# Four cross-attentions and a feed-forward on eight cores: a new plan with unsplit narrow products and values in tiles of the array

## The chip, the cores and the metric

One Trainium2 chip, all eight cores, one sequence of the batch of eight on each; the cores share nothing but the memory they read. The time is device microseconds of the slowest core in one launch.

## The reference

Each core has x (112 rows of 512) and a context (375 rows of 512). Four layers follow one another:

```python
# layers 0 and 1 (narrow): 32 heads of 16, in groups of 4 that share one of 8 key/value heads
q = x @ Wq + bq;  k = ctx @ Wk + bk;  v = ctx @ Wv + bv
x = layernorm(softmax(q k^T / 4 + mask) v @ Wo + bo + x) * gamma + beta
# layer 2 (gated): 16 heads of 32; a = layernorm(ctx) * gamma + beta
x = x + tanh(gate) * (softmax(mask(q k^T / sqrt(32))) v @ Wo.T),  q from x, k and v from a
# layer 3 (wide), twice, then a feed-forward: 16 heads of 128, one more key and value (bias_k, bias_v)
x = x + softmax(q k^T / sqrt(128)) v @ wo + bo,  q from layernorm(x), k and v from ctx
x = x + gelu(layernorm(x) @ w_fc1 + b_fc1) @ w_fc2 + b_fc2
```

All is float32. The context is the same for all layers, so keys and values don't wait for x. There is one weight matrix of 512 x 512 for each q, k, v and o of the narrow and gated layers (k and v of the narrow ones are 512 x 128), four for each of q, k, v, o in each wide attention, and eight for the feed-forward: some 49 MB in all, which every core reads.

## The kernel before, in words

**Products.** Where a product is large, both operands are split into a high and a low part of type float32r (w_h, w_l; ctx_h, ctx_l; xt_h, xt_l), and `product` (L865) adds three products: high x low, low x high, high x high. The rest are plain float32 products. A weight matrix, called a unit, is four chunks of 128 x 512. SP loads it into one of two `stage` buffers (L447); ScalarE (or GpSimd, `HIGH_ENGINE`) copies a chunk to w_h (L619), and VectorE (L1255) or GpSimd (L516) subtracts to get w_l. There are 41 units, so 164 pieces. The units' slots are a ring of three pairs w_h/w_l, five from the wide attentions on. The output matrices of the wide attentions are not split (`wo_raw`, two buffers).

**Phases.** The program is a list of steps (`STEPS`): p (opening), g0 and g1 (the narrow attentions, one step a head), b1 and b2 (the parts between), m (the gated attention, one step a head), b3, w0, b4, w1 (the wide ones) and f (the feed-forward). Every engine walks the same list in order. A narrow head is: score (L997), on VectorE the sum with the mask and the maximum (L1307), on ScalarE the exponential (L674), three transposes on PE (L1030), the high part of the turned probabilities on ScalarE (L690) and the low part on VectorE (L1330), and a third of the value product of the group of four heads before it (`weigh`, L1033: nine float32r products of 448 columns a group). The scores of the narrow heads take three stacked copies of high and low parts at once: PE stacks them with a picking matrix (`stack`, L960), which comes by DMA. For the gated heads twelve DMAs restack the keys into k_s2.

**Queries** take the turned rows of x as the stationary operand and the weights as the moving one (12 float32r products of 512 columns, L945 and L926); the result is rows, which ScalarE copies out (L644, L732) and four transposes turn (L957, L904) before bias and use. The first feed-forward matrix goes the same way (L1114, L1124).

**Fills.** Key, value and wide query products that wait for nothing of x are cut into parts of two products and laid into the steps by a table of counts (`amount` in `plan`, L54): K a head of keys, V a third of the values of four heads, q the queries of four heads, t their transposes, mk and mv gated keys and values, a the transposes of the normed context. Their results wait in banks A[0] and A[1] and are copied out by ScalarE (K, V) or VectorE. `plan` also puts the split pieces into steps, under caps (at most one a step in g0, g1 and m), and the order of SP's loads follows from the order of the units.

**Opening.** SP loads halves of the first unit and of the context, xT, wq and then the rest. PE computes keys, query rows, the second layer's keys and both layers' values ahead of the first score. VectorE takes `delta` (L1437, it needs `wide_v`) ahead of the loop over the steps.

## Time and profile before

| | us |
|---|---|
| median of 3 runs (469.15 to 471.2) | 469.51 |
| the profiled execution | 470.91 |
| its span, slowest core (7) | 469.1 |
| spans of the eight cores | 461.4 to 469.1 |
| PE busy (matmuls; weight loads 335.1) | 416.3 |
| VectorE busy | 280.0 |
| ScalarE busy | 246.5 |
| GpSimd busy | 164.8 |

The granted clock of TensorE is between 0.963 and 0.974 on all cores. 60.65 MB move, 129 GB/s in the mean. Stages are told apart by lines: the first score, the transposes of `spread` (L1087) that end a narrow attention, the scores of L1008 (gated) and L1019 (wide). Busy times are sums of spans in which an engine had at least one instruction running; the mean of a group is how long one lasts, and as products overlap it is longer than the distance from one start to the next.

### The profile page before, as it was taken

The page shows a single profiled execution, that of the slowest core. Times are in us where ns is not written, and L with a number is a line of the kernel's source. Part 1 is how long each engine was busy: PE and PEld are TensorE (multiplying, and loading weights), DVE is VectorE, ACT ScalarE, POOL GpSimd, SP SyncE. Part 2 cuts the span into 40 slices and gives each one's busy share as a digit, 9 for nine tenths or more (in the row PEclk, how much of TensorE's full clock was granted, in tenths as well). Part 3 has the DMA queues.
Part 4 walks back from the last instruction along what each step waited for, and adds up shares of the span by engine and source line. Part 5 has one row for each costly group of instructions (what it writes and reads, how often), then busy time and mean ns, then how long its engine had stood idle before and what let it go on. Part 6 is the DMA issues. An engine that isn't in the chain of part 4 may idle for free.

```text
span 469.1 us, 6814 instructions; the slowest of 8 cores (461.4 to 469.1 us)
## 1 busy us (share of the span) xinstructions
PE 416.3 (89%) x2244; PEld 335.1 (71%) x2244; DVE 280.0 (60%) x630; ACT 246.5 (53%) x610; POOL 164.8 (35%) x174
## 2 busy tenths in 40 slices
PE   2784999997999965998999999999999999997696
PEld 1574888775887845986777787877868888764475
DVE  5455989547894834987385663542477527453471
...
GB/s 178 247 235 88 1 136 46 3 181 147 90 2 2 3 242 170 147 235 90 90 180 182 236 217 214 52 147 179 91 89 180 252 168 147 123 92 179 0 89 21
DMA packets 10567, 60.65 MB, mean 129 GB/s; under 512 B 1522, under 2 KB 2559, under 8 KB 4516
## 3 DMA queue, kind: packets, MB, share of 16 engines
...
HBM read 57.65 MB, written 0.25 MB: 123 GB/s over the span
## 4 chain that ended last, share of the span: by engine, by line
PE 62%; DVE 11%; DMA 10%; ACT 7%; issue 4%; SPq 4%; POOL 2%; ACTq 0%; DVEq 0%
PE bank L926 16%; PE bank L869 13%; PE bank L923 11%; PE bank L1030 6%; PE bank L1081 5%; PE bank L1071 4%; DMA wide_v_b<-wide_v 4%; PE bank L1019 3%; DMA k_raw<-pick 3%; ACT probs L674 2%; SPq L496 2%; DMA wo_raw<-wo 2%; DVE probs L1307 2%; ACT w_h L619 2%; PE bank L997 2%
## 5 line engine op out<-in xcount | busy, mean ns | idle before, releaser
L516 POOL TENSOR_TENSOR w_l<-stage,w_h 128x512 fp32r<-128x512 f32 x86 | 117.4, 1373 | 203.1 <-ACT w_h L619 201.0
L619 ACT ACTIVATE w_h<-stage 128x512 fp32r<-128x512 f32 x139 | 78.2, 623 | 17.5 <-DMA stage<-w 8.8
L1255 DVE TENSOR_TENSOR w_l<-stage,w_h 128x512 fp32r<-128x512 f32 x78 | 64.0, 861 | 25.4 <-ACT w_h L619 25.2
L1030 PE MATMUL bank<-ident,probs 112*125 112x112 f32 (+1 forms) x336 | 57.5, 281 | 9.0 <-DVE probs L1318 3.8
L1030 PEld LDWEIGHTS bank<-ident,probs 112*125 112x125 f32 (+1 forms) x336 | 48.8, 181 | 23.0 <-ACT probs L674 9.9
L674 ACT ACTIVATE probs<-probs,neg_max 112x375 f32<-112x375 f32 x80 | 48.4, 605 | 16.4 <-DVE neg_max L1307 16.3
L1307 DVE CUSTOM_DVE_ANT_0 probs<-bank,mask_b 112x375 f32<-112x375 f32 x80 | 43.3, 544 | 15.9 <-PE bank L1008 8.1
L678 ACT ACTIVATE probs<-bank,neg_max 112x376 f32<-112x376 f32 x32 | 18.4, 575 | 45.8 <-DVE neg_max L1310 45.8
L1310 DVE TENSOR_REDUCE neg_max<-bank 112x1 f32<-112x376 f32 x32 | 17.3, 544 | 30.8 <-PE bank L1019 30.8
L1081 PE MATMUL bank<-wo_raw,o 128*112 128x512 f32 x64 | 32.6, 595 | 3.1 <-DMA wo_raw<-wo 2.7
L1330 DVE TENSOR_TENSOR pt_l<-bank,pt_h 125x336 fp32r<-125x336 f32 x64 | 32.2, 503 | 3.4 <-ACT pt_h L690 3.2
L997 PE MATMUL bank<-k_s,q_s 128*112 128x376 f32 x64 | 26.9, 425 | 6.9 <-DVE neg_max L1307 6.4
L923 PE MATMUL bank<-ctx_h,w_l 128*128 128x376 f32 x128 | 31.6, 358 | 0.3 <-DVE k_raw L1392 0.3
L690 ACT ACTIVATE pt_h<-bank 125x336 fp32r<-125x336 f32 x64 | 28.8, 450 | 5.9 <-PE bank L1030 4.9
L923 PE MATMUL bank<-ctx_l,w_h 128*128 128x376 f32 x128 | 31.6, 356 | 0.0
L742 ACT ACTIVATE v_raw<-bank 126x512 f32<-126x512 f32 x24 | 14.3, 598 | 32.8 <-PE bank L926 32.8
L923 PE MATMUL bank<-ctx_h,w_h 128*128 128x376 f32 x128 | 30.6, 350 | 0.0
L926 PE MATMUL bank<-w_h,ctx_l 128*126 128x512 f32 x96 | 29.5, 422 | 0.0
L926 PE MATMUL bank<-w_l,ctx_h 128*126 128x512 f32 x96 | 27.5, 405 | 0.0
L926 PE MATMUL bank<-w_h,ctx_h 128*126 128x512 f32 x96 | 27.2, 401 | 0.0
L1071 PEld LDWEIGHTS bank<-pt,v_raw 126*128 126x128 f32 x192 | 25.8, 191 | 1.7 <-issue 0.5
L1326 DVE COPY pt<-bank 126x336 f32<-126x336 f32 x32 | 16.1, 504 | 18.0 <-PE bank L1030 17.7
...
## 6 DMA issues: line engine op xcount, KB each, us to landing
...
```

The source lines that it names most:

```text
L516: pool.tensor_tensor(unit_parts(name)[1][:, c], raw, unit_parts(name)[0][:, c], ALU.subtract).then_inc(w_lo_pool, 1)
L619: act.activation(unit_parts(name)[0][:, c], stage[UNIT[name] % 2][:, c], ACT.Copy).then_inc(w_hi_scalar, 1)
L674: act.activation(p[:, 0:S], p[:, 0:S], ACT.Exp, bias=neg_max[:, G:G + 1], scale=-1.0, accum_out=row_sum[:, G:G + 1]).then_inc(exp_done, 1)
L869: last = pe.matmul(to, l, r, start=start and k == 0, stop=stop and k == len(terms) - 1)
L923: last = pe.matmul(b[:, 0:KEYS], wt[:, c, t * P:(t + 1) * P], cx[:, c, 0:KEYS], **flags)
L926: last = pe.matmul(b[0:n_rows, :], cx[:, c, t * n_rows:(t + 1) * n_rows], wt[:, c, :], **flags)
L997: pe.matmul(SB[G % 2][0:L, 0:KEYS], q_s[:, kv // 2, kv % 2, g * L:(g + 1) * L], k_s[:, kv // 2, :], start=True, stop=True).then_inc(s_read ...
L1030: last = pe.transpose(T[G % 2][0:n, c * L:(c + 1) * L], probs[:, G % 4, c * n:(c + 1) * n], ident[0:L, 0:L])
L1071: last = pe.matmul(weighed_bank(N)[:, 0:L], v_raw[:, t, head * P:(head + 1) * P], place(G)[:, t], start=t == 0, stop=t == 2)
L1081: pe.matmul(R[0:L, :], o3[:, N % 4], wo_raw[N // 4 % 2][:, h % 4, :], start=h == 0, stop=h == 15).then_inc(out3_done, 1)
L1255: vec.tensor_tensor(unit_parts(name)[1][:, c], stage[UNIT[name] % 2][:, c], unit_parts(name)[0][:, c], ALU.subtract).then_inc(w_lo_vector, 1)
L1307: vec.tensor_tensor_reduce(probs[:, G % 4, 0:S], SB[G % 2][0:L, 0:S], m[:], scale, FLT_MAX, ALU.add, ALU.min, neg_max[:, G:G + 1]).then_in ...
```

## The change

The plan is redone. Only keys and values of the wide attentions and the second feed-forward matrices stay split units (20 in place of 41, `UNITS`); the other 29 (`RAW`: all queries, narrow and gated keys, values and outputs, wide outputs, the first feed-forward matrices) are loaded into three (later four) `raw` buffers and used as plain float32. For queries and the first feed-forward matrix the weights are the stationary operand and the turned rows xt the moving one (`across`), so the result comes out turned: no copy of rows, no transposes. xt has no parts any more. The probabilities of the narrow and gated heads are copied out once, as float32, by ScalarE or VectorE in turn. `weigh` puts the four heads of a group on 32 output rows each; `weigh2` does so for four gated heads; the gated scores come in pairs on 32 rows of q and k each, from the keys as they are, without restacking. Narrow scores use 64 rows. All high parts are ScalarE's. GpSimd makes the picking matrix, from `ident`. In the opening PE does twelve products of `ident` with itself first, then queries and keys of the first layer; values, second keys, the parts of the context and `delta` move into steps of g0. Fills are laid by cost (`COST`, `ROOM`) in place of counts: g1, nearly empty before, gets one part in every step (15 mk and 17 V). SP's loads are one list, ordered by the step in which their buffer comes free. The number of fill parts by phase is, before and after: g0 24 and 27, b1 26 and 26, g1 2 and 32, b2 42 and 20, m 24 and 17, from b3 on 320 (144 V, 120 K, 48 q, 8 t) and 310 (126 V, 120 K, 64 q, of two products each). Split pieces in g0: 8 before (steps 8 to 15), 12 after (steps 2 to 13: K00, K01, V00).

```diff
-VAT = [0, 128, 240, 336, 416, 512, 624, 752]
-VW = VAT[-1] + 16
...
+VAT = [48 * (kv // 2) + 32 * (kv % 2) for kv in range(KVH)]
+VW = 48 * KVH // 2
...
+PARTS = {"K": 6, "V": 6, "q": 8, "mk": 4, "mv": 4, "a": 1}
+COST = {"K": 38, "V": 49, "q": 38, "mk": 63, "mv": 86, "a": 25}
+
+ROOM = {("g0", s): 40 for s in range(9, 32)}
+ROOM |= dict(zip([("b1", k) for k in range(4)], (150, 340, 110, 380)))
+ROOM |= {("g1", s): 40 for s in range(32)} | {("g1", 0): 80}
+ROOM |= dict(zip([("b2", k) for k in range(4)], (220, 460, 220, 420)))
+ROOM |= {("m", s): 40 for s in range(16)}
+ROOM |= dict(zip([("b3", k) for k in range(5)], (160, 380, 160, 620, 230)))
+ROOM |= {("w0", s): 350 for s in range(15)}
+ROOM |= dict(zip([("b4", k) for k in range(4)], (560, 160, 620, 240)))
+ROOM |= {("w1", s): 390 for s in range(13)}
...
+    def by_scalar(G):
+        return G % 3 == 1 if G < 64 else G < 80
...
         if G < 64:
-            return tuple(t[:, G // 4 % 2, :, G % 4 * L:(G % 4 + 1) * L] for t in (pt_h, pt_l))
+            return pt_g[:, G // 4 % 2, :, G % 4 * L:(G % 4 + 1) * L]
+        return ptm[:, G // 4 % 2, G % 4] if G < 80 else pt3[:, G % 2]
...
+        sp.dma_start(xt[:].rearrange("p c l -> p (c l)"), xT_in).then_inc(xT_landed, 16)
+        load_pieces(("wq", 0), 0, 2, wq_landed[0])
+        load_pieces(("wq", 0), 2, 4, wq_landed[1])
+        load_pieces(("wkv",), 0, 1, k0_landed)
         for half in range(2):
-            load_half(0, half)
             two = slice(2 * half, 2 * half + 2)
             sp.dma_start(ctx_raw[:, two, 0:S], ctxT_in[:, two]).then_inc(ctx_landed[half], 16)
...
+            if half == 0:
+                sp.dma_start(vecs[:], vec_in).then_inc(vec_landed, 16)
+        sp.dma_start(mask[:], mask_in).then_inc(mask_landed, 16)
+        load_pieces(("wkv",), 2, 4, values_landed)
         sp.dma_start(bv[:].rearrange("k i d -> k (i d)"), bv_in.broadcast_to([KT, 2 * P])).then_inc(bv_landed, 16)
-        sp.dma_start(mask[:], mask_in).then_inc(mask_landed, 16)
+        load_pieces(("wkv",), 1, 2, k1_landed)
+        load_split(UNITS[0])
+        sp.dma_start(nat, nat_in).then_inc(nat_landed, 16)
+        sp.dma_start(wide_v, wide_v_in.rearrange("h (k d) -> h k d", k=4)).then_inc(wide_v_landed, 16)
         sp.dma_start(gate[:], gate_in.broadcast_to([L, 1])).then_inc(gate_landed, 16)
-        load(2)
-        sp.wait_ge(pick_made, 1)
-        sp.dma_start(nat, nat_in).then_inc(nat_landed, 16)
-        sp.dma_start(mask_u8[:], mask2_in.broadcast_to([L, S])).then_inc(mask2_landed, 16)
+        load_split(UNITS[1])
...
+        def across(to, name, j, c):
+
+            return pe.matmul(to[:, j * L:(j + 1) * L], raw[SLOT[name]][:, j, c * P:(c + 1) * P], xt[:, c], start=c == 0, stop=c == DC - 1)
...
             for c in range(DC):
-                if i == 0:
-                    pe.wait_ge(ctx_lo, c + 1)
-                    chunk_made(("wkv",), c)
-                last = product(A[i][:, 0:KEYS], [(part_of(("wkv",), c, slice(i * P, i * P + P)), (ctx_h[:, c, 0:KEYS], ctx_l[:, c, 0:KEYS]))],
-                               start=c == 0, stop=c == DC - 1)
+                pe.wait_ge(ctx_landed[c // 2], 16)
+                last = pe.matmul(A[0][:, 0:KEYS], raw[SLOT["wkv",]][:, 0, c * P:(c + 1) * P], ctx_raw[:, c, 0:KEYS], start=c == 0, stop=c == DC - 1)
...
-            return product(T[t // 2][0:KT, t % 2 * 2 * P:(t % 2 + 1) * 2 * P],
-                           [((ctx_h[:, c, rows_t], ctx_l[:, c, rows_t]), part_of(("wkv",), c, slice(2 * P, 4 * P))) for c in range(DC)])
-
-        def query_rows(n, name):
-
-            for c in range(DC):
-                pe.wait_ge(xt_lo, 2 * n + 1 + c // 2)
-                chunk_made(name, c)
-                last = product(SB[0][0:L, :], [(rows_of(c), part_of(name, c, slice(0, D)))], start=c == 0, stop=c == DC - 1)
-            last.then_inc(rows_ready, 1)
-
-        def turn_queries(n, done):
...
+        def second_keys(c):
+            if c == 0:
+                pe.wait_ge(k1_landed, 16)
+                pe.wait_ge(stacked_scalar, 4)
+            last = pe.matmul(R[:, 0:KEYS], raw[SLOT["wkv",]][:, 1, c * P:(c + 1) * P], ctx_raw[:, c, 0:KEYS], start=c == 0, stop=c == DC - 1)
...
+        def values(t, first):
+
+            if t == 0 and first == 0:
+                pe.wait_ge(values_landed, 16)
+            for c in range(first, first + 2):
+                last = pe.matmul(A[t // 2][0:KT, t % 2 * 2 * P:(t % 2 + 1) * 2 * P], ctx_raw[:, c, t * KT:(t + 1) * KT],
+                                 raw[SLOT["wkv",]][:, 2 + c // 2, c % 2 * 2 * P:(c % 2 + 1) * 2 * P], start=c == 0, stop=c == DC - 1)
...
+        def gated_scores(G):
+
+            if G == 64:
+                pe.wait_ge(qm_made, 1)
+                pe.wait_ge(km_made, 4)
+            else:
+                pe.wait_ge(max_ready, G)
+            for h in (G - 64, G - 63):
+                t, j = divmod(h, 4)
+                rows_of = slice(32 * j, 32 * j + 32)
+                pe.matmul(SB[h % 2][0:L, 0:KEYS], qm[rows_of, t * L:(t + 1) * L], km[rows_of, t, :], start=True, stop=True).then_inc(s_ready, 1)
...
-                pe.matmul(SB[G % 2][0:L, 0:KEYS], q_s[:, kv // 2, kv % 2, g * L:(g + 1) * L], k_s[:, kv // 2, :],
-                          start=True, stop=True).then_inc(s_ready, 1)
...
-        def weigh(Q, c):
+        def weigh(Q):
 
...
-            win = slice(VAT[kv] - 16 * kv, VAT[kv] - 16 * kv + P)
-            last = product(O[:, 0:4 * L], [((v_h[:, c, win], v_l[:, c, win]), (pt_h[:, Q % 2, c, :], pt_l[:, Q % 2, c, :]))],
-                           start=kv == 0 and c == 0, stop=kv == KVH - 1 and c == 2)
...
+            pe.wait_ge(*turned_taken(max(G for G in range(4 * Q + 4) if by_scalar(G))))
+            pe.wait_ge(*turned_taken(max(G for G in range(4 * Q + 4) if not by_scalar(G))))
+            pe.wait_ge(v_made, Q + 1)
+            if kv == 0:
+                pe.wait_ge(stacked_vector, 4 * i + 4)
+            j, e = divmod(kv, 2)
+            win = slice(48 * j + 16 * e, 48 * j + 16 * e + 32)
+            for c in range(3):
+                for g in range(4):
+                    last = pe.matmul(O[32 * g:32 * g + 32, j * L:(j + 1) * L], v_g[:, c, win], pt_g[:, Q % 2, c, g * L:(g + 1) * L],
+                                     start=e == 0 and c == 0, stop=e == 1 and c == 2)
+            last.then_inc(o_ready, 1)
...
+        def weigh2(t):
...
+            for c in range(3):
+                for j in range(4):
+                    h = 4 * t + j
+                    last = pe.matmul((R if t == 3 else O)[32 * j:32 * j + 32, t * L:(t + 1) * L], vm[:, c, 32 * h:32 * h + 32], place(64 + h)[:, c],
+                                     start=c == 0, stop=c == 2)
+            last.then_inc(pv_ready, 1)
...
-        def output(name, parts, lo, count, done):
-
-            pe.wait_ge(lo, count)
-            for g in range(4):
-                chunk_made(name, g)
-                last = product(SB[0][0:L, :], [(tuple(o[:, g * L:(g + 1) * L] for o in parts), part_of(name, g, slice(0, D)))],
-                               start=g == 0, stop=g == 3)
+        def output(name, o, signal, count, done):
+
+            pe.wait_ge(signal, count)
+            pe.wait_ge(*raw_arrived(name))
+            for j in range(4):
+                last = pe.matmul(SB[0][0:L, :], o[:, j * L:(j + 1) * L], raw[SLOT[name]][:, j, :], start=j == 0, stop=j == 3)
...
-            for c in range(DC):
-                if u == 0:
-                    pe.wait_ge(xt_lo, 11 + c // 2)
-                chunk_made(("f1", u), c)
-                last = product(SB[u % 2][0:L, :], [(rows_of(c), part_of(("f1", u), c, slice(0, D)))], start=c == 0, stop=c == DC - 1)
+                pe.wait_ge(gelu_done, u - 1)
+            if u == 0:
+                rows_landed_in(5)
+            pe.wait_ge(*raw_arrived(("f1", u)))
+            for j in range(4):
+                for c in range(DC):
+                    last = across(SB[u % 2], ("f1", u), j, c)
             last.then_inc(f1_ready, 1)
...
+        for _ in range(12):
+            pe.matmul(T[0][:, 0:P], ident[:], ident[:], start=True, stop=True)
         for step in STEPS:
             phase, s = step
             if phase == "p":
                 if s == 0:
-                    keys(0)
+                    queries(0, ("wq", 0), q_ready)
                 elif s == 1:
-                    query_rows(0, ("wq", 0))
+                    first_keys()
+                elif s == 2:
+                    stack_queries(0)
+                else:
                     stack_keys(0)
...
+                    if i:
+                        fill(step, 0, 2)
+                    else:
+                        values(0, 0)
                     score(G + 2)
-                    fill(step, 2)
+                    if i:
+                        fill(step, 2)
+                    else:
+                        values(0, 2)
+                elif step in (("g0", 1), ("g0", 2), ("g0", 3), ("g0", 4)):
+                    values((s + 1) // 2, (1 - s % 2) * 2)
                 turn(G)
                 if s + 3 < NH:
                     score(G + 3)
-                if s >= 5 and s % 4:
-                    weigh(G // 4 - 1, s % 4 - 1)
+                if step == ("g0", 7):
+                    weigh(0)
+                elif s % 4 == 1 and s >= 5 and G >= 9:
+                    weigh(G // 4 - 1)
+                elif step in (("g0", 8), ("g0", 12), ("g0", 16), ("g0", 20)):
+                    second_keys(s // 4 - 2)
```

## Rows read from the trace of the kernel before

**Rows 1.** Busy time by stretches: us, busy us and count by engine, PEclk, DMA share, GB/s.

```profile
0.00:41.30 41.30, 20.81 (x98) 16.23 (x98) 20.23 (x35) 16.58 (x36) 11.35 (x29) 0.92 0.84 208
41.30:83.90 42.60, 39.95 (x238) 35.29 (x238) 37.67 (x111) 40.08 (x114) 15.59 (x13) 0.96 0.15 54
83.90:105.20 21.30, 19.61 (x110) 15.66 (x111) 10.10 (x23) 10.39 (x24) 12.26 (x25) 1.00 0.27 100
105.20:145.50 40.30, 36.33 (x204) 31.02 (x204) 33.37 (x101) 35.47 (x103) 14.03 (x15) 0.92 0.21 70
145.50:179.90 34.40, 26.80 (x137) 21.41 (x135) 16.31 (x27) 11.41 (x23) 6.93 (x5) 0.97 0.46 114
179.90:207.50 27.60, 25.38 (x218) 23.69 (x219) 23.42 (x79) 21.41 (x58) 10.28 (x8) 0.91 0.56 196
207.50:432.40 224.90, 218.44 (x1130) 171.26 (x1128) 123.55 (x230) 95.88 (x217) 87.80 (x75) 1.00 0.44 152
432.40:469.10 36.70, 28.97 (x121) 20.57 (x119) 15.40 (x27) 15.27 (x36) 6.59 (x5) 0.89 0.11 35
```

**Rows 2.** Timeline around the first exponential: start us, us, engine, line, operation, idle before.

```profile
39.40 1.41 DVE L1437 TENSOR_TENSOR delta<-wide_v_b 16x256 f32<-16x256 f32 x1 [4.46 <-DMA wide_v_b<-wide_v]
...
41.31 0.61 ACT L674 ACTIVATE probs<-probs,neg_max 112x375 f32<-112x375 f32 x1 [7.64 <-DVE neg_max L1307]
```

**Rows 3.** Waits: who waited for whom, us in total, times, longest us.

```profile
PE bank L1008 <- DMA k_s<-km_h: 7.3, 1, 7.3
```

**Rows 4.** Chain of waits in the first wide attention: start us, us, what.

```profile
250.50 3.24 PE bank L926 x14
253.74 0.66 PE bank L1071 x6
254.40 0.86 PE bank L1081 x2
...
269.60 2.08 PE bank L923 x12
```

**Rows 5.** Timeline of PE in one narrow head of g1.

```profile
122.19 0.48 PE L1030 MATMUL bank<-ident,probs 112*125 112x112 f32 x3
122.44 0.40 PE L997 MATMUL bank<-k_s,q_s 128*112 128x376 f32 x1
122.69 0.36 PE L869 MATMUL bank<-pt_h,v_l 125*128 125x448 f32 x1
...
123.30 0.48 PE L1030 MATMUL bank<-ident,probs 112*125 112x112 f32 x3
```

**Rows 6.** Timeline of ScalarE in the same head.

```profile
122.23 0.61 ACT L674 ACTIVATE probs<-probs,neg_max 112x375 f32<-112x375 f32 x1
...
122.82 0.45 ACT L690 ACTIVATE pt_h<-bank 125x336 fp32r<-125x336 f32 x1
123.15 0.61 ACT L674 ACTIVATE probs<-probs,neg_max 112x375 f32<-112x375 f32 x1
```

**Rows 7.** Costliest groups of the page: the two halves of a weight piece.

```profile
L516 POOL TENSOR_TENSOR w_l<-stage,w_h 128x512 fp32r<-128x512 f32 x86 | 117.4, 1373 | 203.1 <-ACT w_h L619 201.0
L619 ACT ACTIVATE w_h<-stage 128x512 fp32r<-128x512 f32 x139 | 78.2, 623 | 17.5 <-DMA stage<-w 8.8
```

**Rows 8.** The page's rate of DMA in 40 slices of 11.7 us.

```profile
GB/s 178 247 235 88 1 136 46 3 181 147 90 2 2 3 242 170 147 235 90 90 180 182 236 217 214 52 147 179 91 89 180 252 168 147 123 92 179 0 89 21
```

**Rows 9.** Timeline of PE: stacking products of the second narrow attention.

```profile
104.40 0.49 PE L963 MATMUL bank<-q_h,pick_b 32*128 32x448 f32 x4 [0.20 <-DVE q_l L1271]
104.70 0.39 PE L963 MATMUL bank<-q_l,pick_b 32*128 32x448 f32 x4
```

**Rows 10.** Timeline of PE in m: last value products of a head.

```profile
195.27 0.21 PE L869 MATMUL bank<-ptm_l,vm_h 125*32 125x112 f32 x1
195.33 0.21 PE L869 MATMUL bank<-ptm_h,vm_h 125*32 125x112 f32 x1
195.38 0.40 PE L923 MATMUL bank<-ctx_l,w_h 128*128 128x376 f32 x1
```

1126 lines of the change are left out of this document (495 added, 631 removed).

## The prediction, made before the changed kernel was run

> **What bounds the kernel now.** I read first the busy time by stretches [rows 1]; the reader is to see where TensorE (PE) is full and where it is not. Of the 469.1 us PE is busy 416.3. From 207.5 to 432.4 us, the two wide attentions, it is busy 218.4 of 224.9: that part is bound by PE's work, and only less work there saves time. The idle time lies elsewhere: 20.5 us in the opening (to 41.3), 7.6 us between the second narrow attention and the gated scores (145.5 to 179.9), 7.7 us in the feed-forward, some 2 to 4 us in each other stretch. In three of them the granted clock is also only 0.89 to 0.92.
>
> Then the rows on what ended those waits. The first exponential starts at 41.31 because VectorE takes `delta` from `wide_v` ahead of the first score, and `wide_v` is there only at 39.40 [rows 2]. PE waits 7.3 us for the DMAs that restack the gated keys [rows 3]. Then the chain of waits, for what a product costs when PE is never short of work [rows 4], and one narrow head in the timeline, for what a head costs each engine [rows 5, 6].
>
> **Prices.** By [rows 4] a float32r product is 3.24/14 = 0.232 us for 512 columns and 2.08/12 = 0.173 for 376. A float32 product shows as two records: 6 records of 112 columns take 0.66 us, so 0.22 a product; 2 records of 512 columns take 0.86. On the straight line between these, 376 columns cost 0.64 and 256 columns 0.45. Against that stand three float32r products: 0.70 for 512 columns and 0.52 for 376. So plain float32 costs PE more, not less: mk 16 x 0.12 = +1.9 us, mv 12 x 0.16 = +2.0, each narrow output projection 4 x 0.16 = +0.6 (against that rate). For queries the operands change places too: 16 products of 112 columns, 3.5 us, for 12 of 512, 2.8 us, and four transposes (0.08 each, [rows 5]: three and their drain take 0.25), 3.1 together: +0.4 for each of eight wide query units, the four f1 units and the narrow ones. What is saved is work of ScalarE, VectorE and GpSimd: 20 instead of 41 weight units are split, so 84 fewer pieces at 0.62 us of ScalarE or 1.37 of GpSimd for each half [rows 7], and the copies of q rows and f rows between product and transpose.
>
> **Opening.** It now needs only what it uses: rows, wq, the first key weights, context, vectors, 2.7 MB. The rate row [rows 8] gives 178 GB/s in the first slice of 11.7 us (2.1 MB) and 247 in the next: the last context half is there at 11.7 + 0.6/0.25 = 14.2 us. The queries are made before. Then two key products 1.3 us (twice that at the low clock), high and low part 1.1, stacking 0.7 to 1.5, copies out 0.8, score and maximum 0.8: the first exponential at 19 to 22.5; I take 21, against 41.3. This is the largest term. GpSimd makes the picking matrices in some fifteen small operations, covered by the same wait for context; if each cost 1 us it would still be level with it.
>
> **g0.** Steps 0 to 4 carry twelve value products (12 x 0.45 = 5.4) beside turn and score, 0.50 a head [rows 5]: 7.9 us. Steps 5 to 13 are ScalarE's: exp 0.59 [rows 6], a third of a copy 0.12, a split 0.62, so 1.33 x 9, and 1.5 for context and q copies: 13.5. Steps 14 to 31 are PE's: 0.50 + a quarter of W, with 18 key parts (0.35) and four `a` (0.3) 7.4, and two second-key products 1.3.
>
> W is the value product of a group of four heads: before nine float32r products, three in 0.61 us [rows 5], 1.83; now 12 float32 products of 112 columns, 32 rows of output each, on four places of the array: 24 records x 0.11 = 2.64 us one after the other. Whether places overlap, the stacking products show: eight of 448 columns in four row groups run from 104.40 to 105.09, 0.69 us [rows 9], where eight at 0.203 would take 1.62: a factor of 2.3. No row of before has four column groups. Ends 0.66 (four at once) and 2.64; I take 1.3, the factor 2, since the two records of a product share a place.
> The Trainium skill (TensorE: Matmul & The Clock Gate, Part 3: Packing small matmuls) has three column tiles at 2.38x; by it W were 1.1 and the sum 3 to 4 us lower, an estimate of that page.
>
> With W/4 = 0.33 steps 14 to 31 are 15 + 8.7 = 23.7, and g0 is 45.1 + 1.9 to start = 47, against 42.6.
> To it a stall: the third split unit, V00, is wanted at step 10, about 36 us. In the queue ahead of it are 9.1 MB (context and first weights, nat, rows, three whole split or raw units and wo, wq1); with itself 10.1 MB, and [rows 8] moves 7.7 MB in 35.2 us and 0.235 a us at best after it: 45 us. ScalarE stands in order behind that wait with the exponentials. Ends 0 and 9; I take 6.
>
> **b1** changes little: 21 (before 21.3). **g1** has a fill part in every step, where it had two in all: 15 mk steps at 0.50 + 0.33 + 0.64 = 1.47 and 17 V steps at 1.30: 44.2, and 2.3 to start: 46.5 against 40.3, of which 17.3 us is work taken from later. ScalarE (0.71 a head) is below that, and VectorE, busy 33.4 us in g1 now [rows 1], gets a third fewer copies; what the two save is worth nothing there. **b2** loses the restacking wait: spread and values 1.7, V 0.5, twelve mv 10.3, output 3.4, turn 0.4, queries 3.5, K 2.4, idle 2.3: 24.5 against 34.4. **m**: turn 0.25, gated score 0.47 (0.64 alone, 0.32 if a pair overlaps), K 0.35, a quarter of W: 1.4 x 16 and 3.5 to start = 26 against 27.6. **207.5 to 432.4**: fills in those steps sum to 128.1 us against 133.9 (before 144 V, 120 K, 48 q parts and 8 t; now 126 V, 120 K, 64 q), output of m +0.6, values of m +0.7, of 6.5 idle 4 goes with the splits: 224.9 - 8.5 = 216.4. PE has its work there whatever the other engines save. **Feed-forward**: +1.4 of products, -1 of waits for splits: 37.
>
> **Sum**: 21 + 47 + 6 + 21 + 46.5 + 24.5 + 26 + 216.4 + 37 = 445.4, and 1.8 around the span (the profiled execution is 470.9): 447.2. That execution is 1.4 above the median 469.5: forecast 446.
>
> **Rivals.**
> A. Column places do not overlap: W is 2.64. Twenty groups x 1.34 = +27, the gated pairs +2.6: 475, slower. It decides from W of about 2.5 on. For it: the same LDWEIGHTS and rows feed all four places, and no row shows them at once. Against it: [rows 9] for row groups.
> B. Every change between the array's shapes drains it. There are two a narrow head (score on 64 rows, values or transposes on all) and some 40 in m: 168. A drain is at most what a score's record lasts beyond its share of a full stream, 0.40 [rows 5] - 0.17 [rows 4] = 0.23: +38, 484, slower; it decides from 0.15 each. Against it: 32-column value products of before are 0.05 apart, and the full-size product after the last of them starts 0.05 behind it [rows 10].
> TensorEngine Tiling (Array Packing), Key Properties, of the Trainium skill says that changing the mode drains the engine; by that rule B holds, the row speaks against any price that matters.
> C. The better end: four places at once (W 0.8, -10 us in narrow steps, half of which ScalarE then bounds) and V00 in time (-6): 435.
> D. The queue is worse: V00's full 9 us, a low clock behind it (+3), another unit late by as much as wo was: 456. For it: 20 units and 29 raw ones still come by one in-order queue of SP, each held by a wait on its buffer; against it: raw ones have three or four buffers.
>
> **Chances**: forecast (441 to 451) 0.5, C 0.2, D 0.17, A 0.09, B 0.04. A measurement tells 0.5%, 2.3 us, from no change. A's milder half (W near 2.3) ends near 470, so same 0.04; slower 0.08; faster 0.88. Likeliest's own range 440 to 452; with C and D and the open term W the range is 433 to 463.
>
> **What would show it.** Opening: first exp of `probs` at 21 us. Products of v_g and pt_g: 12 in 1.3 us. A wait of ScalarE's split on the DMA of `stage` near 36 us, up to 9. No wait ahead of the first gated score. The wide stretch some 8 us shorter with PE over 97% busy. Wrong it would be if narrow heads come out at 1.6 us and more, or if a raw unit is waited for in the wide heads.

## The result, and the profile after

The changed kernel takes **485.3 us** in its median (482.4 to 491.5) where the kernel before takes 470.2 beside it: a ratio of 1.030, with a 95% interval of 1.023 to 1.037. It is slower. Forecast was 446, faster.

The slowest core differs from run to run by several us. I read core 1, whose span of 483.3 us and 1.8 around it give the median. In some executions of any kernel the cores of a die show a lower clock and take longer, in e9 to e12 in all of them (the kernel before takes 481.8 us there): the medians below count every execution, the ratios only the others, and e9 to e12 are read stage by stage, on cores whose wide stretches show a clock of 0.99 or 1.00.

The page of the changed kernel (of its slowest core, 5), its busy line, the clock by slices, and the two halves of a weight piece, which answer [rows 7]:

```profile
PE 459.2 (94%) x2648; PEld 347.6 (71%) x2648; DVE 202.0 (41%) x514; ACT 188.7 (39%) x477; POOL 89.3 (18%) x103
...
PEclk9657555999999999575899999999999999999899
...
L499 POOL TENSOR_TENSOR w_l<-stage,w_h 128x512 fp32r<-128x512 f32 x49 | 65.5, 1349 | 339.7 <-ACT w_h L603 339.7
...
L603 ACT ACTIVATE w_h<-stage 128x512 fp32r<-128x512 f32 x80 | 45.8, 622 | 6.9 <-PE bank L877 4.4
```

The work of the other engines fell as the diff says: GpSimd takes 49 low halves instead of 86, ScalarE splits 80 pieces instead of 139. PE rose from 416 to 459 us busy. The clock row has two dents, in slices 2 to 7 and 17 to 19, the narrow attention g0 and the gated one m; a five is TensorE at 1.2 GHz instead of 2.4.

Busy time by stretches, core 1 of the changed kernel, cut at the same events as [rows 1] (us, busy us and count of PE, PEld, DVE, ACT, POOL, clock, DMA share, GB/s):

```profile
0.00:18.20 18.20, 14.50 (x83) 11.56 (x84) 3.85 (x12) 5.49 (x13) 6.72 (x23) 0.97 0.88 237
18.20:89.30 71.10, 67.76 (x385) 48.57 (x384) 39.22 (x107) 34.73 (x96) 19.23 (x22) 0.70 0.46 132
89.30:108.80 19.50, 17.18 (x127) 13.30 (x127) 8.93 (x20) 6.03 (x14) 5.78 (x12) 1.00 0.40 140
108.80:162.40 53.60, 53.23 (x382) 36.45 (x378) 29.04 (x90) 31.36 (x89) 6.24 (x5) 1.00 0.18 62
162.40:184.70 22.30, 22.00 (x112) 13.10 (x111) 9.01 (x16) 4.48 (x9) 3.55 (x3) 1.00 0.34 111
184.70:225.60 40.90, 34.71 (x147) 21.36 (x147) 15.60 (x62) 16.53 (x46) 0.00 (x0) 0.54 0.16 60
225.60:444.50 218.90, 215.92 (x1243) 175.26 (x1242) 88.15 (x196) 80.94 (x188) 45.20 (x36) 0.99 0.42 146
444.50:483.30 38.80, 31.02 (x185) 26.28 (x183) 6.85 (x13) 8.66 (x23) 2.25 (x2) 0.91 0.10 34
```

The miss of 38 us sits in three rows:

| stage | before | forecast | after, core 1 | after - forecast |
|---|---|---|---|---|
| opening | 41.3 | 21 | 18.2 | -2.8 |
| g0 | 42.6 | 47 + 6 | 71.1 | +18.1 |
| b1 | 21.3 | 21 | 19.5 | -1.5 |
| g1 | 40.3 | 46.5 | 53.6 | +7.1 |
| b2 | 34.4 | 24.5 | 22.3 | -2.2 |
| m | 27.6 | 26 | 40.9 | +14.9 |
| wide | 224.9 | 216.4 | 218.9 | +2.5 |
| feed-forward | 36.7 | 37 | 38.8 | +1.8 |

In g0 the clock is 0.70 and in m 0.54, with PE busy in 95% and 85% of the time. In g1 the clock is full and PE is never idle, and still the stage is 7 us over: each head costs more than was worked out. One narrow head of g1 shows what, in PE's timeline (core 4; start us, us, engine, line, operation, count), against [rows 5]:

```profile
119.78 0.48 PE L991 MATMUL bank<-ident,probs 112*125 112x112 f32 x3
120.19 0.43 PE L969 MATMUL bank<-k_s,q_s 64*112 64x376 f32 x1
120.55 0.90 PE L854 MATMUL bank<-a_f,raw 128*128 128x376 f32 x2
121.28 0.48 PE L991 MATMUL bank<-ident,probs 112*125 112x112 f32 x3
121.69 0.42 PE L969 MATMUL bank<-k_s,q_s 64*112 64x376 f32 x1
122.04 0.78 PE L1006 MATMUL bank<-pt_g,v_g 125*32 125x112 f32 x24
122.75 0.58 PE L854 MATMUL bank<-a_f,raw 128*128 128x376 f32 x1
```

Read the starts, not the durations. From the transposes to the score it is 0.41 us, from the score to the next product 0.35; in [rows 5], where the score ran over 128 rows, both are 0.25. So the score on 64 rows costs 0.26 us more, though its own record is hardly longer (0.42 to 0.40). The twelve value products, on the other hand, take 0.71 us from their start to the next product.

The first exponential, which answers [rows 2], is at 18.2 us and waits for nothing but its maximum, and there is no wait like [rows 3] in the changed kernel:

```profile
18.22 0.61 ACT L649 ACTIVATE probs<-probs,neg_max 112x375 f32<-112x375 f32 x1 [1.48 <-DVE neg_max L1255]
```

The stall in g0, in the waits of core 6 from 17.9 to 84.4 us (who waited for whom: us, times, longest):

```profile
ACT w_h L603 <- DMA stage<-w: 10.2, 2, 7.5
...
PE bank L991 <- ACT probs L649: 8.8, 4, 6.8
```

ScalarE stands behind a weight's DMA, and PE behind ScalarE's exponentials, as forecast, but at g0's step 6, for K01, the second split unit, and not for V00 at step 10.

### The profile page after: what moved, and what is told of

Its sections match the earlier page's. It is cut to its first block, busy times and chain, and to the rows that moved or that the text cites. A ratio compares the mean times of both kernels' runs of the same rounds, so it can differ in the third digit from the quotient of the medians.

```text
span 489.6 us, 7225 instructions; the slowest of 8 cores (473.5 to 489.6 us)
## 1 busy us (share of the span) xinstructions
PE 459.2 (94%) x2648; PEld 347.6 (71%) x2648; DVE 202.0 (41%) x514; ACT 188.7 (39%) x477; POOL 89.3 (18%) x103
## 3 DMA queue, kind: packets, MB, share of 16 engines
q1 hardware_dynamic: 9380, 54.75, 33.9%
## 4 chain that ended last, share of the span: by engine, by line
PE 85%; DVE 5%; issue 3%; DMA 2%; POOL 2%; ACT 1%; SPq 1%; DVEq 0%; ACTq 0%; POOLq 0%
PE bank L880 14%; PE bank L877 13%; PE bank L828 11%; PE bank L991 9%; PE bank L1043 5%; PE bank L969 5%; PE bank L1033 4%; PE bank L980 4%; PE bank L1006 3%; PE bank L854 3%; DMA ctx_raw<-ctxT 2%; PE bank L819 2%; PE bank L905 2%; PE bank L956 2%; PE bank L1057 1%
## 5 line engine op out<-in xcount | busy, mean ns | idle before, releaser
L499 POOL TENSOR_TENSOR w_l<-stage,w_h 128x512 fp32r<-128x512 f32 x49 | 65.5, 1349 | 339.7 <-ACT w_h L603 339.7
L991 PEld LDWEIGHTS bank<-ident,probs 112*125 112x125 f32 (+1 forms) x336 | 59.4, 210 | 21.3 <-DVE probs L1266 10.0
L828 PEld LDWEIGHTS bank<-xt,raw 128*128 128x128 f32 x480 | 58.0, 196 | 4.3 <-DMA raw<-raw 1.1
L828 PE MATMUL bank<-xt,raw 128*128 128x112 f32 x480 | 58.8, 280 | 1.5 <-DMA raw<-raw 0.9
L649 ACT ACTIVATE probs<-probs,neg_max 112x375 f32<-112x375 f32 x80 | 48.3, 605 | 30.0 <-DVE neg_max L1255 29.5
L603 ACT ACTIVATE w_h<-stage 128x512 fp32r<-128x512 f32 x80 | 45.8, 622 | 6.9 <-PE bank L877 4.4
L877 PE MATMUL bank<-ctx_l,w_h 128*128 128x376 f32 x128 | 36.3, 390 | 0.0
L1043 PE MATMUL bank<-raw,o 128*112 128x512 f32 x64 | 32.4, 593 | 0.0
L969 PE MATMUL bank<-k_s,q_s 64*112 64x376 f32 x64 | 31.0, 490 | 1.2 <-DVE k_s L1230 1.2
L877 PEld LDWEIGHTS bank<-ctx_h,w_l 128*128 128x128 f32 x128 | 23.6, 208 | 10.6 <-issue 6.4
L877 PEld LDWEIGHTS bank<-ctx_l,w_h 128*128 128x128 f32 x128 | 23.6, 205 | 6.4 <-issue 5.4
L1209 DVE TENSOR_TENSOR w_l<-stage,w_h 128x512 fp32r<-128x512 f32 x31 | 22.0, 749 | 14.7 <-ACT w_h L603 14.5
## 6 DMA issues: line engine op xcount, KB each, us to landing
ctx_raw<-ctxT SPq DMA_DIRECT2D x2, 375.0 KB, 11.5
```

What stands on the lines that cost most here:

```text
L499: pool.tensor_tensor(unit_parts(name)[1][:, c], stage[UNIT[name] % 2][:, c], unit_parts(name)[0][:, c], ALU.subtract).then_inc(w_lo_pool, 1)
L603: act.activation(unit_parts(name)[0][:, c], stage[UNIT[name] % 2][:, c], ACT.Copy).then_inc(w_hi, 1)
L649: act.activation(p[:, 0:S], p[:, 0:S], ACT.Exp, bias=neg_max[:, G:G + 1], scale=-1.0, accum_out=row_sum[:, G:G + 1]).then_inc(exp_done, 1)
L828: return pe.matmul(to[:, j * L:(j + 1) * L], raw[SLOT[name]][:, j, c * P:(c + 1) * P], xt[:, c], start=c == 0, stop=c == DC - 1)
L877: done = pe.matmul(b[:, 0:KEYS], wt[:, c, t * P:(t + 1) * P], cx[:, c, 0:KEYS], **flags)
L969: pe.matmul(SB[G % 2][0:L, 0:KEYS], q_s[half, kv // 2, g * L:(g + 1) * L], k_s[half, kv // 2, :], start=True, stop=True).then_inc(s_ready, 1)
```

## The experiments

In the expectations g0, g1 and m run from the first to the last exponential of their heads: in the changed kernel 57 to 72, 46.4 and 34 to 39 us by core. The rows here are cut as [rows 1] is, which gives 2 to 7 us more to each.

**1. Is the opening's gain what the change is needed for?** The kernel before, with `delta` taken at g0's step 12 and not ahead of the first score:

```
-        vec.wait_ge(wide_v_landed, 16)
-        vec.tensor_tensor(delta[:], wide_v[:, 2:4], wide_v[:, 0:2], ALU.subtract)
+                if step == ("g0", 12):
+                    vec.wait_ge(wide_v_landed, 16)
+                    vec.tensor_tensor(delta[:], wide_v[:, 2:4], wide_v[:, 0:2], ALU.subtract)
```

> The kernel before with one edit: VectorE takes delta at step g0,12 instead of ahead of the first score; nothing is left out. Theory 1 (the opening of before is set by the wait on wide_v): the first exponential comes at about 35.5 us instead of 41, and the kernel is 5 to 6 us faster. Theory 2 (what was lost in the opening comes back later, since the loads of the first steps are then late): the first exponential is as early, but g0 grows by as much and the time is within 1 us of before.

Measured: 468.0 us, ratio 0.993 (0.990 to 0.996). The first exponential (core 7):

```profile
37.85 0.61 ACT L674 ACTIVATE probs<-probs,neg_max 112x375 f32<-112x375 f32 x1 [1.77 <-DVE neg_max L1307]
```

It moved from 41.3 to 37.9, the stages behind it are within 1.3 us of what they were. So 3 us of the opening were `delta`, less than the 5 to 6 of Theory 1. The other 20 would be the split weights and the order of the DMAs that the change redid; no run takes these two apart.

**2. Does the stall bring the low clock?** The changed kernel without splits in g0's steps 6 to 13:

```
+    cap |= {("g0", s): 0 for s in range(6, 14)}
```

> The changed kernel with no split piece in steps g0,6 to g0,13, so that K01 is split in steps 14 to 17 and V00 in 18 to 21. Theory A (ScalarE's wait of 7.5 us for the stage DMA of K01 is a loss of its own, and the idle PE behind it drops the clock): that wait goes, g0 shrinks from about 62 us to 50 or less on an undisturbed core, and its granted clock is over 0.9; the kernel gains 12 us or more. Theory B (the clock is low in g0 because its products fill only a part of the array, whatever PE's idle time): the 7 us of the wait go, the clock in g0 stays under 0.85, the gain is 5 to 7 us.

Measured: 485.3 us in its median (478.4 to 537.6), ratio 1.022 (1.013 to 1.031). From its first to its last exponential g0 takes 54 to 58 us on seven cores and 67 on core 3, where it took 57 to 72; by core its clock is 0.66 to 0.89. Core 6 of it, in two pieces around the fall of the clock:

```profile
28.00:33.00 5.00, 3.42 (x37) 2.28 (x36) 5.00 (x14) 4.80 (x14) 4.42 (x10) 1.00 1.02 223
33.00:38.00 5.00, 5.00 (x34) 3.14 (x33) 3.16 (x11) 1.40 (x4) 0.13 (x1) 0.52 0.79 238
```

The wait for the DMA is gone, PE has 1.6 us of idle time in 5, and the clock falls behind it to 0.5 all the same. It stays there to 57 us although PE is busy without a gap from 33 on. So idle time may come before the fall, but it isn't what keeps the clock down: Theory B comes nearer, though the median gained nothing of its 5 to 7 us. In [rows 1] the same stage has a clock of 0.96.

**3 and 4. Busy time or size of the products?** In each gated head of m, two products more, once of 128 rows and 128 columns, once of 32 and 32:

```
                turn(G)
+                for d in range(2):
+                    pe.matmul(R[0:128, 0:KEYS], ctx_h[0:128, d, 0:128], ctx_h[0:128, d, 0:KEYS], start=True, stop=True)
```

> The changed kernel with two more products in each gated head, 128 x 128 weights by 376 columns of float32r into a bank that nobody reads: 32 products, 5.5 us of PE at 173 ns each. Theory B (a low clock where the products fill part of the array): the clock of the gated stretch rises from 0.57 to over 0.9, and the stretch shrinks from 37 us to 32 or less although PE has more to do. Theory A (the clock falls through the idle time before the first gated score, and later gaps keep it low): the clock rises too, if the gaps are filled. Theory C (the clock in m has nothing to do with what PE does there): the clock stays and the stretch grows by 5.5 to 11 us.

> As the run with two full-size products in each gated head, but on 32 rows and 32 columns of the array: as many instructions and as many columns of moving data, a sixteenth of the array. Theory B: the clock of the gated stretch stays near 0.57 and the stretch is as long as in the changed kernel or longer. Theory A (only PE's idle time counts): the clock rises as with the full-size products, and the stretch shrinks as much.

Measured: 491.2 us (1.036, 1.031 to 1.040) and 509.2 us (1.067, 1.061 to 1.073). m on core 0 of the one and of the other:

```profile
183.30:218.30 35.00, 26.20 (x173) 17.37 (x173) 15.60 (x62) 16.59 (x46) 0.00 (x0) 0.95 0.18 68
```

```profile
184.40:233.10 48.70, 42.23 (x171) 23.29 (x171) 15.60 (x62) 16.54 (x46) 0.00 (x0) 0.55 0.10 38
```

The full products bring the clock up on some cores (0.86 to 0.95 on three, 0.58 to 0.70 on the other five, where the changed kernel has 0.52 to 0.70) and cost more than they bring: Theory B's 32 us and 0.9 were not reached on most cores. The small ones leave it at 0.51 to 0.55 on every core. PE is busy there 87% of the time, hardly more than the 85% of the changed kernel, so these two runs speak for the size of the products but don't settle that busy time has no part; run 12 does.

**5, 6 and 7. Which products?** Scores on all 128 rows (the other heads' rows in them, so that the scores are not those of one head); three full value products for the twelve of 32 columns (three heads of each group are left out of the values); and both.

```
-                pe.matmul(SB[G % 2][0:L, 0:KEYS], q_s[half, kv // 2, g * L:(g + 1) * L], k_s[half, kv // 2, :],
+                pe.matmul(SB[G % 2][0:L, 0:KEYS], q_s[:, kv // 2, g * L:(g + 1) * L], k_s[:, kv // 2, :],
...
-                for g in range(4):
-                    last = pe.matmul(O[32 * g:32 * g + 32, j * L:(j + 1) * L], v_g[:, c, win], pt_g[:, Q % 2, c, g * L:(g + 1) * L],
+                last = pe.matmul(O[0:128, j * L:(j + 1) * L], v_g[:, c, 0:128], pt_g[:, Q % 2, c, 0:L],
```

> Changed kernel; every narrow and every gated score multiplies all 128 rows of the stacked queries and keys where it took 64 or 32 of them. The number of products and of columns is the same; the scores are no longer those of one head. Theory R (the low clock in g0 and m comes from products that fill few rows of the array): mean granted clock of m rises from 0.52-0.70 to over 0.85 and m takes 26 to 29 us (34 to 38 in the changed kernel), g0 0.9 and 45 to 50 us (57 to 68), total 455 to 468. Theory C (it comes from the value products that fill 32 columns at a time, or from the idle time): nothing moves, 480 to 488. Theory P (pairs of gated scores on two row groups overlap now): m gets 16 x 0.15 = 2.4 us longer at most, at an equal clock.

> Changed kernel; a group's twelve value products of 32 columns are replaced by three of 128 columns, in the narrow heads and in m (three of the four heads of a group are left out of the values). The twelve take 0.78 us together at the full clock, three take 0.66, so PE has the same work in time. Theory C (narrow value products keep the clock low): m at a clock over 0.85 and 26 to 29 us, g0 45 to 50 us, total 455 to 468. Theory R (the scores do it): nothing moves but some 0.1 us a group, 479 to 486.

> Changed kernel with both edits: scores on all 128 rows, and three full value products for the twelve narrow ones (the same parts of the result are left out). If narrow products of either kind are the cause (theories R or C) then m is at 0.85 or more with 26 to 29 us and g0 at 0.9 with 45 to 50: 452 to 467. Theory I (the clock falls because PE has idle time in g0 steps 5 to 13 and in m, whatever its products look like, and is slow to come back): m and g0 stay at 0.6 to 0.8, 475 to 485.

Measured: 457.9 us (0.969, 0.964 to 0.974), 494.0 (1.047, 1.043 to 1.052) and 452.5 (0.959, 0.956 to 0.962). g0, g1 and m of e5 (core 2):

```profile
22.90:82.10 59.20, 45.70 (x382) 37.54 (x381) 38.11 (x107) 34.46 (x96) 19.19 (x22) 0.86 0.49 144
...
101.70:146.10 44.40, 43.66 (x378) 33.61 (x378) 28.80 (x90) 30.46 (x89) 6.27 (x5) 1.00 0.20 74
...
168.30:197.70 29.40, 22.93 (x148) 15.47 (x147) 16.14 (x61) 16.84 (x46) 0.00 (x0) 1.00 0.21 82
```

g1 and m of e6 (core 2):

```profile
107.90:161.00 53.10, 52.72 (x256) 37.28 (x253) 29.04 (x90) 31.36 (x89) 6.25 (x5) 1.00 0.18 61
...
183.00:223.70 40.70, 34.23 (x111) 21.87 (x111) 15.64 (x62) 16.58 (x46) 0.00 (x0) 0.54 0.13 44
```

For m the scores alone account for it: its clock goes from 0.54 to 1.00 on all eight cores and its time from 40.9 to 29.4 us. The value products have no part in m's clock: e6 leaves it at 0.54, and g1 half a us shorter. (As a whole e6 is 9 us slower than the changed kernel, outside both theories; g0 takes 64 to 83 us in it for 60 to 75, and why is open.) They do have a price in time, which shows once the scores are full. g1 of e7 (core 1), against 44.4 us in e5:

```profile
97.00:139.80 42.80, 42.07 (x252) 34.44 (x253) 28.84 (x90) 30.50 (x89) 6.25 (x5) 1.00 0.22 76
```

That is 1.6 us for eight groups, 0.20 each. In PE's timeline of e5 (core 4) a group's first value product starts 0.33 behind the score and the fill product behind the group takes 0.73 to the next start; in e7 it is 0.24 and 0.64. So going into the four 32-column places and out of them costs too. Beside a score on 64 rows this doesn't show, as the product behind such a score comes 0.35 later whatever it is.

What I had not expected is g1: 44.4 us in place of 53.6 at the same full clock, 9.2/32 = 0.29 us a head. PE's timeline in e5 (core 4) has the gaps of [rows 5] again:

```profile
119.63 0.48 PE L991 MATMUL bank<-ident,probs 112*125 112x112 f32 x3
119.88 0.40 PE L969 MATMUL bank<-k_s,q_s 128*112 128x376 f32 x1
120.12 0.79 PE L854 MATMUL bank<-a_f,raw 128*128 128x376 f32 x2
```

In g0 e5 has 13.5 us in which PE is idle: with the heads faster, the DMAs of the weights are later for them.

**8. Filling g0's idle time.** As in e2, with two full-size float32 products in each of g0's steps 6 to 11 and the second key's products at steps 12 to 18:

```
+                if phase == "g0" and 6 <= s < 12:
+                    pe.wait_ge(stacked_scalar, 4)
+                    for _ in range(2):
+                        pe.matmul(R[:, 376:504], ident[:], ident[:], start=True, stop=True)
```

> Changed kernel without splits in g0 steps 6 to 13 (as in e2_splits_later, 485.3 us in its median, g0 54 to 58 us, clock 0.80 to 0.88), with two extra full-size float32 products (128x128 by 128 columns, some 0.25 us each) in each of g0 steps 6 to 11, and the second key's products at steps 12 to 18 instead of 8 to 20. Theory I or F (the clock falls where ScalarE bounds the heads and PE is partly idle, 28 to 33 us): PE is filled there, the clock stays at 1.0, g0 takes 46 to 49 us, 468 to 474 in all. Theory N (the narrow products alone hold it low, idle time or not): it falls a few us later all the same, g0 54 to 60, 476 to 486.

Measured: 483.7 us (474.7 to 487.7), the profiled execution 480.4: above what Theory I forecast. m's clock is 0.52 to 0.74, hardly better than in the changed kernel. g0's clock by core is 0.94, 0.97, 0.86, 1.00, 0.97, 0.72, 0.87 and 0.91. Core 3:

```profile
22.50:75.90 53.40, 51.45 (x407) 38.88 (x405) 38.20 (x107) 34.59 (x96) 19.26 (x22) 1.00 0.56 164
```

Theory I holds in part: filled up, g0 keeps its clock on most cores, but core 5 loses it all the same. And 53.4 us at the full clock, 3.0 of them the extra products, is where g0 stands without a low clock. That is still more than the 48.9 of e10 below at 0.91, which is as it should be if the scores' shape costs time there too.

**9 and 10. The same result with full rows.** `q_s` gets a second place for each pair and `qm` four for each tile, cleared once; the halves (quarters) are copied each to its place, so zeros fill the other rows. e10 adds the cap of e2.

```
-        q_s = alloc(g, "q_s", [P, 4, 4 * L], F32R)
+        q_s = alloc(g, "q_s", [P, 4, 2, 4 * L], F32R)
...
+            for b in range(2):
+                half = slice(64 * b, 64 * b + 64)
+                last = act.activation(q_s[half, pair, b], Q_BANK[pair][half, 0:4 * L], ACT.Copy)
...
-                pe.matmul(SB[G % 2][0:L, 0:KEYS], q_s[half, kv // 2, g * L:(g + 1) * L], k_s[half, kv // 2, :],
+                pe.matmul(SB[G % 2][0:L, 0:KEYS], q_s[:, kv // 2, kv % 2, g * L:(g + 1) * L], k_s[:, kv // 2, :],
```

> Changed kernel with the queries of the narrow and gated scores put between zeros (two copies of half the rows for a narrow pair, four of a quarter of the rows for the gated ones), so that each score multiplies all 128 rows and gives the same result as before; e5_scores_on_all_rows (457.9 us) did this with garbage in the rows. Theory S (what costs is the change to the array's 64- or 32-row shape and back: 0.27 us a head at the full clock, and the low clock that follows it): zeros do not matter, 456 to 461, g1 37.5, m 27 at clock 1.0; copies and clearing add 0.5 to 2 us. Theory Z (the clock follows the useful work in the array, zeros not counted): g1 37.5 but m and g0 keep clocks of 0.6 to 0.8, 470 to 480.

> e9_padded_scores with the caps of e2_splits_later (no weight split in g0 steps 6 to 13, so ScalarE never stands behind a weight's DMA). In e5 g0 took 49 to 57 us with PE busy 43: 6 to 13 us of waiting for that DMA. Theory D (that wait is pure loss): g0 43 to 46, total 446 to 451, below both kernels. Theory M (the splits moved back pile up later, or the next wait takes its place): 454 to 458.

Measured: 462.7 and 453.4 us beside 481.8 of the kernel before. On e9's core 4 g1 is 44.5 us and m 29.5 at clock 1.00, as in e5 to a tenth: zeros in the rows do as well as the other heads' numbers. Its g0, and that of e10's core 4:

```profile
18.60:78.00 59.40, 47.23 (x384) 38.66 (x382) 37.37 (x109) 35.39 (x97) 19.10 (x22) 0.84 0.50 152
```

```profile
18.20:67.10 48.90, 44.83 (x385) 36.62 (x383) 37.80 (x108) 34.72 (x97) 19.64 (x22) 0.91 0.67 186
```

PE's idle time in g0 goes from 12.2 to 4.1 us: the wait for the DMA was pure loss once the scores were full. In e2 the same cap had brought little; the likely reason is that the low clock ate what it freed. g0's clock is still 0.89 to 0.93 in e10, and what keeps it from 1.00 is open.

**11 and 13. The change of shape by itself.** One product of 64 rows by 16 columns ahead of each narrow score of e9; one of 32 rows by 16 columns ahead of each gated score of e10.

```
+                pe.matmul(SB[G % 2][0:L, 496:512], q_s[half, kv // 2, kv % 2, g * L:(g + 1) * L], k_s[half, kv // 2, 0:16], start=True, stop=True)
...
+                pe.matmul(SB[h % 2][0:L, 496:512], qm[rows_of, j, t * L:(t + 1) * L], km[rows_of, t, 0:16], start=True, stop=True)
```

> e9_padded_scores with one product of 64 rows by 16 columns ahead of every narrow score, into unused columns of the same bank: the shape changes twice a head as in the changed kernel, with next to no work in that shape. Theory S: g1 +0.27 to 0.35 x 32 = 9 to 11 us on 37.5, and the clock of g0 falls to 0.65 to 0.85 as in the changed kernel; 477 to 490. Theory K (a product on few rows is slow or keeps the clock low by its own columns): g1 +0.1 x 32 = 3 us, clock of g0 unchanged against e9, 462 to 466.

> e10_padded_and_splits_later (m 27.1 us at clock 1.0) with one product of 32 rows by 16 columns ahead of each gated score, in unused columns of the bank. Theory S (the change of shape by itself is what costs, and what the low clock in m follows): m 33 to 38 us at a clock of 0.52 to 0.75, as in the changed kernel. Theory F (the clock fell because the gated scores filled only 32 rows of the array): the clock of m stays at 0.95 or more; m is 27 + 16 x 0.3 = 32 at most if a change costs as much as in the narrow heads, and 28 if not.

Measured: 478.8 us for e11 (462.7 for e9 beside it), 453.6 for e13 (0.965, 0.961 to 0.969), where the same kernel without the small products takes 446.4 (run 14). PE's timeline in g1 of e11 (core 5), then m of e13 (core 1):

```profile
122.32 0.48 PE L1003 MATMUL bank<-ident,probs 112*125 112x112 f32 x3
122.73 0.26 PE L980 MATMUL bank<-k_s,q_s 64*112 64x16 f32 x1
122.92 0.42 PE L981 MATMUL bank<-k_s,q_s 128*112 128x376 f32 x1
```

```profile
156.90:193.50 36.60, 30.14 (x181) 19.44 (x180) 16.19 (x62) 17.27 (x46) 0.00 (x0) 1.00 0.15 49
```

g1 of e11 takes 54.9 us, 10.4 more than e9: 0.33 a head for a product with almost no columns. The transposes are again 0.41 ahead of the 64-row product, against 0.25 ahead of a full one. So the price is that of going into the smaller shape and out of it. g0's clock in e11 is 0.73 to 0.86 by core, against 0.79 to 0.91 in e9, with the same middle value of 0.85: Theory S has g1's time right, Theory K the clock. In m it is 7.2 us for sixteen (0.45 each), against 29.4 without them (run 14), and the clock stays at 1.00 on all eight cores. Theory F is right on the clock, but m, 33.9 us by its exponentials, is above F's 32; a change costs more there than in the narrow heads. The two costs come apart: small products of 16 columns take the time and leave the clock, and m's clock had fallen only with scores of 376 columns on few rows.

**12. The same edit in the kernel before.** Its narrow scores on the 64 rows that hold the half, instead of on all 128 with zeros:

```
-                pe.matmul(SB[G % 2][0:L, 0:KEYS], q_s[:, kv // 2, kv % 2, g * L:(g + 1) * L], k_s[:, kv // 2, :],
+                half = slice(kv % 2 * 64, kv % 2 * 64 + 64)
+                pe.matmul(SB[G % 2][0:L, 0:KEYS], q_s[half, kv // 2, kv % 2, g * L:(g + 1) * L], k_s[half, kv // 2, :],
```

> Kernel before with its narrow scores taken on the 64 rows that hold the pair's half instead of all 128 (the padding zeros are left out of the product, the result is the same). Theory S: 0.27 us a head where PE bounds (g1, most of g0), so +8 in g1 (32.8-35 to 41-44) and +5 to 10 in g0, with longer low-clock stretches there: 483 to 500. If the cost needs the rest of the change (column places, float32 products, fewer products a head), 470 to 475.

Measured: 550.8 us beside 481.8. g0 and g1 (core 6):

```profile
41.10:109.20 68.10, 67.59 (x237) 52.38 (x238) 40.38 (x111) 41.89 (x114) 16.61 (x16) 0.65 0.10 35
...
130.40:201.30 70.90, 68.90 (x203) 50.49 (x204) 33.79 (x101) 36.78 (x103) 14.09 (x16) 0.57 0.12 40
```

Against [rows 1] that is +25.5 and +30.6 us, more than any theory had; and the other cores are no better: g0 takes 67 to 83 us by core. PE is busy 97 to 99% of both stages, at clocks of 0.65 and 0.57, where it had been busy 90 to 94% at 0.92 to 0.96. This one line is enough, without anything else of the change, and a busy PE doesn't prevent it. But 64-row scores don't always bring it: in g1 of the changed kernel, with a fill of full products in every head, they run at 1.00. How much hangs on what stands between the scores was not measured.

**14. The repaired kernel against the one before.** e10 once more.

> The kernel of e10_padded_and_splits_later once more (453.4 us beside 481.8 of the kernel before). Stage by stage e10 has: opening 18 to 25, g0 44 to 46, g1 37.5, m 27.1. If the granted clock of the wide stretches is 1.0 again, as it is in most jobs, 446 to 450 against 470 to 472: ratio 0.945 to 0.958.

Measured: **446.4 us** (445.0 to 446.9) beside 470.7: 0.948 (0.946 to 0.951). It beats both kernels. Core 6, whose opening takes 24.1 us and g1 44.5; here are g0, m and the wide stretch:

```profile
24.10:73.10 49.00, 44.59 (x384) 36.76 (x382) 37.31 (x108) 34.59 (x97) 19.56 (x22) 0.91 0.59 170
...
159.00:188.40 29.40, 22.91 (x149) 15.46 (x147) 16.17 (x61) 16.80 (x46) 0.00 (x0) 1.00 0.20 73
188.40:405.90 217.50, 214.53 (x1242) 174.08 (x1242) 88.30 (x197) 80.86 (x188) 45.23 (x36) 1.00 0.45 147
```

**15. From which height on?** Scores on rows 0 to 95 of the stacked operands (not those of one head).

```
-                pe.matmul(SB[G % 2][0:L, 0:KEYS], q_s[half, kv // 2, g * L:(g + 1) * L], k_s[half, kv // 2, :],
+                pe.matmul(SB[G % 2][0:L, 0:KEYS], q_s[0:96, kv // 2, g * L:(g + 1) * L], k_s[0:96, kv // 2, :],
```

> Changed kernel with narrow and gated scores on rows 0 to 95 of the stacked operands (garbage scores). If the cost begins at 64 rows or fewer, because the array is then taken as smaller tiles: g1 37.5 us, m 27.1 at clock 1.0, total 456 to 460, as e5_scores_on_all_rows. If every product that is not on 128 rows costs it: g1 46.4, m 34 to 38, 480 to 488.

Measured: 456.5 us (0.970, 0.967 to 0.974). g1 and m of core 5:

```profile
102.40:146.90 44.50, 43.77 (x378) 33.73 (x378) 28.84 (x90) 30.48 (x89) 6.26 (x5) 1.00 0.21 75
...
169.10:198.50 29.40, 22.91 (x149) 15.49 (x147) 16.15 (x61) 16.82 (x46) 0.00 (x0) 1.00 0.20 75
```

96 rows behave as 128 do, in both costs. It is the scores on 64 and 32 rows, and the kernel before had none of them in its attention heads: its gated scores ran over 96 rows.

## Why the prediction was wrong

**The step that failed** is the price of a narrow head, "0.50 a head [rows 5]", and with it the clock, which the sum took as full in g0 and m without giving a reason. The price was read from a score over 128 rows and put to one over 64, as if only the columns counted. At the full clock the changed head costs 0.29 us more (e5), 9.2 us in g1: more than g1's whole miss of 7.1. In g0 and m the same scores also brought the half clock: m at 40.9 us against 29.4 with full rows, g0 at 71.1.

The gated score's 0.47 was no fault. A round of two gated heads at the full clock, from transposes to transposes, in the changed kernel (core 0, before its clock falls) and then in e14 with full rows (core 6):

```profile
185.96 0.58 PE L991 MATMUL bank<-ident,probs 112*125 112x112 f32 x3 [1.09 <-DVE probs L1266]
...
189.67 0.58 PE L991 MATMUL bank<-ident,probs 112*125 112x112 f32 x3 [1.10 <-DVE probs L1266]
```

```profile
167.42 0.58 PE L1002 MATMUL bank<-ident,probs 112*125 112x112 f32 x3 [0.83 <-DVE probs L1280]
...
171.11 0.58 PE L1002 MATMUL bank<-ident,probs 112*125 112x112 f32 x3 [0.83 <-DVE probs L1280]
```

They take 3.71 and 3.69 us. The two scores of a pair share one way in and out and overlap, and PE waits either way (1.1 and 0.8 us), so no price of the shape is left to see. In m, then, the 11.5 us are the low clock's alone, and in g1, at 1.00 throughout, the 9.2 are the change of shape's alone. In g0 both act and a longer head also hides the DMA's wait; there I can't divide them.

Full scores take 485.3 down to 457.9 (e5), 27 of the 39 us of the miss. Moving the splits takes another 9 (462.7 to 453.4, e9 to e10) to 11 (457.9 in e5 to 446.4 in e14). That the two together come out at the forecast's 446 is chance: the forecast held 6 us of stall that e14 doesn't have, and on its core 6 e14 is 3 us above the forecast in the opening and 3 in m.

**Rival B** was the one that happened, with a chance of 0.04. Its rule, changes of shape drain the array, is that of the Trainium skill (TensorEngine Tiling (Array Packing), Key Properties). The trace agrees, for row places and column places: e11 and e13 charge 0.33 and 0.45 us for a way in and out of a small row tile, g1 of e5 0.14 to 0.15 a change, where B had allowed for up to 0.23, and g1 of e7 0.20 a group for the column places. I had set [rows 10] against it: value products of 32 columns with no gap to the full product behind them. But they run over 125 rows, and all go to the same 32 output rows, one place and not four. They say nothing of a product that is low in rows, nor of one in four places.

Rows that did bear on it lay in the kernel before: the stacking products on 32 rows, of which [rows 9] shows a pair of lines. I read from them only that places overlap. Those of the first attention (core 7), between full products of 256 columns that start 0.12 apart:

```profile
31.38 0.28 PE L869 MATMUL bank<-w_h,ctx_h 128*125 128x256 f32 x1
31.59 0.48 PE L963 MATMUL bank<-q_h,pick_b 32*128 32x448 f32 x4
31.89 0.38 PE L963 MATMUL bank<-q_l,pick_b 32*128 32x448 f32 x4
32.21 0.38 PE L869 MATMUL bank<-w_h,ctx_l 128*125 128x256 f32 x1
32.43 0.28 PE L869 MATMUL bank<-w_l,ctx_h 128*125 128x256 f32 x1
```

The last full product takes 0.21 to the next start and the first one behind takes 0.22: 0.09 and 0.10 too much. The second four small ones take 0.32, where 448 columns are 0.20 by the forecast's own rate. That is some 0.3 us for a way in and out, an estimate from these rows, and it is the size that the runs then showed. B's total, 484, is close by chance: it counted 168 changes and no low clock.

**The clock** was in the forecast only as 3 us in rival D. That PE can be busy in 95% of the time at a mean clock of 0.70 for 71 us (g0) was in no view of the kernel before: no stretch of [rows 1] is below 0.89.

**The stall**, forecast at 6 us (0 to 9) for V00 at step 10: it came at step 6, for K01, 7.5 us at the longest (core 6). The mechanism was right, the unit wrong. In the sum it counts for the 9 to 11 us above, once the heads run at their speed: the term was too small as well.

**Value products (W)**, forecast 1.3 us, ends 0.66 and 2.64: 0.71 us, and some 0.2 more for the way in and out beside full scores. The four column places overlap nearly fully, 2.64/0.71 = 3.7. Rival A is refuted, and C's 0.8 for W was near. The Trainium skill (TensorE: Matmul & The Clock Gate, Part 3: Packing small matmuls) has 2.38 for three such places at 512 columns; here four gave 3.7 at 112.

**Opening**, forecast 21: 18.2, and up to 24.5 on other cores. Right, and the largest gain. **b1, b2**: 19.5 and 22.3 for 21 and 24.5; right, a little dear. The wait for restacked keys is gone. **Wide stretch**: 218.9 for 216.4, 217.5 in e14; the fall of 8.5 was 6.0 to 7.4. **Feed-forward**: 38.8 for 37. **m** with full scores is 29.4, not 26: PE waits there 0.8 us in each pair of heads for the scaled probabilities, which the forecast had left out.

**Outside the range.** 485.3 lies above 463. The range was built from the forecast's own terms and from C and D, and B's and A's ends, 484 and 475, were cut off as improbable. Had B been given what a shape without a price of its own deserves, the range would have had to reach it.
